# A conditioned state-space block: split first-chunk products, a new order of turn 0, and b2 added with the residual

**Trace summary.** The page is one execution under the profiler, slowest core; times in us unless marked ns, Lnnn a source line. Parts: engine busy times, 40 slices in busy tenths (PEclk is TensorE's granted clock), DMA queues, the critical chain, the costliest instruction groups (busy, mean ns, idle before and its releaser), DMA issues.

```text
span 102.8 us, 2051 instructions
## 1 busy us (share of the span) xinstructions
PE 97.7 (95%) x662; PEld 84.1 (82%) x662; DVE 76.6 (74%) x300; ACT 54.4 (53%) x121; POOL 66.1 (64%) x119
## 2 busy tenths in 40 slices
PE   5999999999999999999988999999999999999990
PEld 5896689696777989896968897989698988888880
DVE  5299978898999887799697949955984489807072
ACT  0612927892565274845954495469527362373600
POOL 2986496838994999588999897889789234000000
PEclk9999999999999999999999999999999999999999
DMA  1578990000000000200200020002001100020202
GB/s 29 153 226 233 258 357 26 6 0 3 0 0 0 0 13 0 102 0 0 102 0 0 6 102 0 0 23 85 0 0 64 38 0 0 10 102 0 102 26 77
DMA packets 4536, 5.51 MB, mean 54 GB/s; under 512 B 871, under 2 KB 2349, under 8 KB 4526
## 3 DMA queue, kind: packets, MB, share of 16 engines
q1 hardware_dynamic: 4108, 5.18, 15.5%
q10 hardware_dynamic: 290, 0.20, 0.8%
q0 software_dynamic: 128, 0.00, 0.1%
HBM read 3.29 MB, written 2.10 MB: 52 GB/s over the span
## 4 chain that ended last, share of the span: by engine, by line
PE 48%; POOL 24%; DVE 14%; issue 5%; ACT 5%; POOLq 0%; DVEq 0%
PE p_y L1024 16%; POOL rstd L287 8%; PE p_h L989 5%; PE p_t L873 5%; PE p_h L993 4%; PE p_h L990 4%; POOL skip_part L310 4%; ACT n L774 3%; POOL w L355 3%; POOL x_shifted L302 2%; PE p_bc L877 2%; DVE w_part L622 2%; DVE w L646 2%; DVE raw_stats L453 2%; POOL var_eps L281 2%
## 5 line engine op out<-in xcount | busy, mean ns | idle before, releaser
L799 ACT ACTIVATE h<-p_h,b_col 128x512 f32<-128x512 f32 x32 | 21.6, 687 | 24.2 <-PE p_h L993 21.3
L1024 PE MATMUL p_y<-w_sb,h 128*128 128x128 f32 x232 | 30.5, 276 | 0.0
L1024 PEld LDWEIGHTS p_y<-w_sb,h 128*128 128x128 f32 x232 | 28.2, 192 | 0.6 <-ACT h L799 0.3
L287 POOL TENSOR_TENSOR rstd<-var_eps,minus_half 128x4 f32<-128x4 f32 x16 | 16.7, 1045 | 0.3
L774 ACT ACTIVATE n<-x_sb,norm_bias,rstd 128x128 f32<-128x128 f32 x32 | 13.2, 487 | 4.4 <-POOL norm_bias L292 4.4
L989 PE MATMUL p_h<-v_hi,w_lo 128*128 128x512 f32 x28 | 12.3, 441 | 0.0
L993 PE MATMUL p_h<-v_lo,w_hi 128*128 128x512 f32 x28 | 11.1, 398 | 0.2 <-DVE v_lo L655 0.2
L990 PE MATMUL p_h<-v_hi,w_hi 128*128 128x512 f32 x28 | 11.0, 394 | 0.0
L596 DVE TENSOR_TENSOR z<-p_bc,shift_state 128x128 f32<-128x128 f32 x15 | 4.3, 286 | 8.2 <-PE p_bc L925 4.2
L355 POOL TENSOR_TENSOR w<-w_part,shift 128x512 f32<-128x512 f32 x5 | 6.4, 1289 | 4.6 <-DVE w_part L622 4.6
L319 POOL TENSOR_TENSOR skip<-skip_part,x_shifted 128x512 f32<-128x512 f32 x6 | 7.9, 1316 | 2.0 <-DVE w L646 1.3
(11 more groups left out here) (223 smaller groups left out, 203.4 us busy)
## 6 DMA issues: line engine op xcount, KB each, us to landing
x_sb<-in_x_dram SPq DMA_DIRECT2D x8, 256.0 KB, 5.0
out_dram<-y SPq DMA_DIRECT2D x7, 256.0 KB, 2.0
w_sb<-in_L_cond_W_dram SPq DMA_DIRECT2D x2, 256.0 KB, 5.2
wmod<-in_L_cond_Wm_dram SPq DMA_DIRECT2D x1, 256.0 KB, 3.4
out_dram<-y SPq DMA_DIRECT2D x4, 64.0 KB, 1.6
wmod<-in_L_cond_Wm_dram ACTq DMA_DIRECT2D x1, 128.0 KB, 2.5
wmod<-in_L_cond_Wc_dram SPq DMA_DIRECT2D x1, 128.0 KB, 3.6
cond_sb<-in_cond_dram ACTq DMA_DIRECT2D x1, 64.0 KB, 1.9
```

Source lines behind the costliest of these rows:

```text
L287: pool.tensor_tensor(rstd[k][:, c, :], var_eps[k][:, c, :], minus_half[:, :], ALU.pow) \
L799: nc.scalar.activation(h[:, c % 2, f, :], p_h[f % 2][:, :], ACT.Gelu_apprx_tanh, bias=b1_col[:, f:f + 1]).then_inc(h_ready, 1)
L1024: ins = pe.matmul(ff_bank[:, j * D:(j + 1) * D], h[:, c % 2, f, j * NB:(j + 1) * NB], w2_sb[:, f, :], start=False, stop=ends)
```

**Timings so far.**

- median of 3 runs: 104.92 us (104.81 to 105.0)
- the profiled execution, its own time: 104.53 us
- its span in the profile: 102.8 us
- TensorE busy: 97.7 us (95%)
- VectorE busy: 76.6 us (74%)
- GpSimd busy: 66.1 us (64%)
- ScalarE busy: 54.4 us (53%)

**Task.**

```python
mod = t @ Wm + bm
shift_a, scale_a, gate_a, shift_ff, scale_ff, gate_ff = jnp.split(mod, 6, axis=-1)
y_mod = _ln(y) * (1 + scale_a[:, None]) + shift_a[:, None]
a_y = _s5(y_mod, ...)          # a complex state of 32 per row, carried over the steps
y = y + gate_a[:, None] * a_y
cond = t @ Wc + bc
scale_c, shift_c = jnp.split(cond, 2, axis=-1)
y_norm = _ln(y) * (1 + scale_c[:, None]) + shift_c[:, None]
y_mod = y_norm * (1 + scale_ff[:, None]) + shift_ff[:, None]
h = jax.nn.gelu(y_mod @ W1 + b1)     # 128 -> 512
ff_y = h @ W2 + b2                   # 512 -> 128
return y + gate_ff[:, None] * ff_y
```

**Patch.**

- Chunk 0's w1 products are made of the split parts as in the other chunks; the order of the three is now high by high, low part of w1, low part of v. GpSimd makes the low part of w1 first, before the tables of the skip, and VectorE makes the low part of v of chunk 0.
- In turn 0 several calls trade places on GpSimd, VectorE, ScalarE and TensorE.
- The product that adds b2 goes away. GpSimd makes `ff_shift` = gate_ff * b2 once, and `y1_ff` = y1 + ff_shift is made for each chunk, by VectorE for chunks 0 to 3 and by GpSimd for chunks 4 to 7. The residual of y2 is then y1_ff.
- D and b2 come into all partitions by a broadcast DMA, where D was spread by a product with ones and b2 was split into two rows.

The diff, cut to its core:

```diff
+RESIDUAL_BY_VECTOR = 4
...
+            sp.dma_start(d_rows[:, :], D_diag.rearrange("(o n) -> o n", o=1).broadcast_to([128, D])).then_inc(d_landed, 16)
             sp.dma_start(w1_sb[:, :], W1).then_inc(w1_landed, 16)
             sp.dma_start(w2_sb[:, :, :], W2.rearrange("(f k) d -> k f d", k=D)).then_inc(w2_landed, 16)
-            for row in (0, 32):
-                sp.dma_start(b2_rows[row:row + 1, :], b2.rearrange("(o n) -> o n", o=1)).then_inc(b2_landed, 16)
+            sp.dma_start(b2_rows[:, :], b2.rearrange("(o n) -> o n", o=1).broadcast_to([128, D])).then_inc(b2_landed, 16)
...
 GpSimd
+            def residual_with_bias(c):
+                pool.wait_ge(ff_shift_ready, 1)
+                pool.wait_ge(y1_ready, c + 1)
+                pool.tensor_tensor(steps(y1_ff[:, c, :]), steps(y1[:, c, :]), over_steps(ff_shift), ALU.add) \
+                    .then_inc(residual_ready, 1)
+            def shift_of_ff():
+                pool.wait_ge(b2_landed, 16)
+                pool.tensor_tensor(ff_shift[:, :], gate_ff[:, :], b2_rows[:, :], ALU.mult).then_inc(ff_shift_ready, 1)
...
-            pool.memset(ones_r[:, :].bitcast(F32), 1.0)
-            pool.memset(b2_split[:, :].bitcast(F32), 0.0).then_inc(ones_r_ready, 1)
...
             pool.wait_ge(w_ready, 1)
+            low_w1()
             skip_tables()
+            shift_of_ff()
             shift_x(2)
-            low_w1()
             rstd_of(0, 3)
+            rstd_of(1, 1)
             scale_skip(2)
-            rstd_of(1, 1)
-            pool.wait_ge(w_ready, 2)
             add_skip(2)
+            shift_x(3)
             rstd_of(0, 4)
-            shift_x(3)
+            rstd_of(1, 2)
             scale_skip(3)
-            rstd_of(1, 2)
             add_skip(3)
...
+                if RESIDUAL_BY_VECTOR <= i < NC - 1:
+                    residual_with_bias(i)
+                if i == NC - 2:
+                    residual_with_bias(NC - 1)
 VectorE
-            dve.scalar_tensor_tensor(c_minus_q_im, num_re, ratio_im, t2, ALU.mult, ALU.subtract).then_inc(q_ready, 1)
-            dve.scalar_tensor_tensor(c_q_re, num_re, ratio_re, t1, ALU.mult, ALU.add).then_inc(q_ready, 1)
-
             def multiply_by_q():
                 by_copy = [R, 2, R]
+                dve.scalar_tensor_tensor(c_minus_q_im, num_re, ratio_im, t2, ALU.mult, ALU.subtract).then_inc(q_ready, 1)
+                dve.scalar_tensor_tensor(c_q_re, num_re, ratio_re, t1, ALU.mult, ALU.add).then_inc(q_ready, 1)
...
-                dve.tensor_tensor(y2[:, c, :], ff_bank[:, :], y1[:, c, :], ALU.add).then_inc(y2_ready, 1)
+                dve.tensor_tensor(y2[:, c, :], ff_bank[:, :], y1_ff[:, c, :], ALU.add).then_inc(y2_ready, 1)
...
-            raw_stats_of(0, 1, [0, 1])
+            raw_stats_of(0, 1, [0])
             state(0, 0)
-            raw_stats_of(0, 1, [2, 3])
+            raw_stats_of(0, 1, [1, 2, 3])
             state(0, 1)
...
             state(1, 1)
+            low_v(0)
             scale_input(2)
-            split_b2()
...
             mean1(4)
+            gate_state(2)
             low_v(1)
-            gate_state(2)
             add_state(2)
             raw2(2)
             mean2(2)
+            residual_with_bias(0)
             state(3, 0)
...
                     state(i + 2, 0)
+                if i < RESIDUAL_BY_VECTOR:
+                    residual_with_bias(i)
                 if i >= 2 and i + 2 < NC:
                     state(i + 2, 1)
 ScalarE
-            nc.scalar.copy(d_rows[:, :], p_h[1][:, 2 * D:3 * D])
...
-            act.wait_ge(b2_landed, 32)
-            act.wait_ge(ones_r_ready, 1)
-            nc.scalar.copy(b2_split[0:1, :], b2_rows[0:1, :])
-            nc.scalar.copy(b2_hi[32:33, :], b2_rows[32:33, :]).then_inc(b2_hi_ready, 1)
...
             high_v(1)
-            norm1(4)
             for i in range(1, NC):
                 gelu(0, i)
                 gelu(1, i)
+                if i == 1:
+                    norm1(4)
 TensorE, hidden(f, c)
                 tile = slice(f * D, (f + 1) * D)
+                pe.matmul(p_h[f % 2][:, :], w1_hi[:, tile], hi, start=True, stop=False)
+                if c == 0 and f == 0:
+                    pe.wait_ge(w1_split, 1)
+                pe.matmul(p_h[f % 2][:, :], w1_lo[:, tile], hi, start=False, stop=False)
+                if f == 0:
+                    pe.wait_ge(v_lo_ready, c + 1)
+                pe.matmul(p_h[f % 2][:, :], w1_hi[:, tile], lo, start=False, stop=True).then_inc(w1_done, 1)
-                if c == 0:
-                    pe.matmul(p_h[f % 2][:, :], w1_sb[:, tile], v_first[:, :], start=True, stop=True) \
-                      .then_inc(w1_done, 1)
-                    return
-                pe.matmul(p_h[f % 2][:, :], w1_lo[:, tile], hi, start=True, stop=False)
-                pe.matmul(p_h[f % 2][:, :], w1_hi[:, tile], hi, start=False, stop=False)
...
-                    pe.matmul(ff_bank[:, part.start * D:part.stop * D].rearrange("p (s d) -> p s d", d=D), ones_r[:, :],
-                              b2_split[:, :].unsqueeze(1).to_broadcast([128, width, D]), start=True, stop=False)
...
-            pe.matmul(p_h[1][:, 2 * D:3 * D], ones[:, :], rows[:, 8 * D:9 * D], start=True, stop=True) \
-              .then_inc(mod_a_in_psum, 1)
...
             feed_forward(0, 0)
+            hidden(2, 0)
             state_carried(2)
-            hidden(2, 0)
             hidden(3, 0)
             turn_n(3)
             feed_forward(1, 0)
+            state_outputs(2)
             turn_w(1)
             feed_forward(2, 0)
-            state_outputs(2)
             feed_forward(3, 0)
...
-                if i == 1:
+                if i <= 2:
                     turn_n(i + 3)
                     feed_forward(2, i)
                     turn_w(i + 1)
```

More of the change, by code:

```diff
@@ L58, in conditioned_s5_block @@
         wmod = sb("wmod", [D, 8 * D])
-        rows = sb("rows", [128, 9 * D])
+        rows = sb("rows", [128, 8 * D])
         ones = sb("ones", [128, 128])
@@ L74, in conditioned_s5_block @@
         w2_sb = sb("w2_sb", [D, NF, D])
[L75 to L78, removed]
+        b2_rows = sb("b2_rows", [128, D])
         scale1T = sb("scale1T", [D, NB])
@@ L139, in conditioned_s5_block @@
         w = sb("w", [NB, RING, CW])
-        v_first = sb("v_first", [D, CW])
         v_hi = sb("v_hi", [D, RING, CW], F32R)
@@ L143, in conditioned_s5_block @@
         h = sb("h", [D, 2, NF, CW])
+        ff_shift = sb("ff_shift", [NB, D])
+        y1_ff = sb("y1_ff", [NB, NC, CW])
         y2 = sb("y2", [NB, NC, CW])
@@ L171, in conditioned_s5_block @@
         const_chain, ident_ready = sem("const_chain"), sem("ident_ready")
-        ones_ready, ones_r_ready, signs_ready = sem("ones_ready"), sem("ones_r_ready"), sem("signs_ready")
+        ones_ready, signs_ready = sem("ones_ready"), sem("signs_ready")
         rows_zeroed = sem("rows_zeroed")
@@ L192, in conditioned_s5_block @@
         w1_hi_ready, w1_split = sem("w1_hi_ready"), sem("w1_split")
-        b2_hi_ready, b2_split_ready = sem("b2_hi_ready"), sem("b2_split_ready")
         raw_ready, stats_ready = [sem("raw1_ready"), sem("raw2_ready")], [sem("stats1_ready"), sem("stats2_ready")]
@@ L206, in conditioned_s5_block @@
         w1_done, h_ready, w2_done = sem("w1_done"), sem("h_ready"), sem("w2_done")
+        ff_shift_ready, residual_ready = sem("ff_shift_ready"), sem("residual_ready")
         gated_ff_ready, y2_ready, stored = sem("gated_ff_ready"), sem("y2_ready"), sem("stored")
@@ L361, in low_w1 @@
                     .then_inc(w1_split, 1)
+            def shift_of_ff():
+                pool.wait_ge(b2_landed, 16)
+                pool.tensor_tensor(ff_shift[:, :], gate_ff[:, :], b2_rows[:, :], ALU.mult).then_inc(ff_shift_ready, 1)
             def skip_tables():
                 pool.wait_ge(skip_parts_ready, 1)
+                pool.wait_ge(d_landed, 16)
                 pool.tensor_tensor(gate_d[:, :], gate_a[:, :], d_rows[:, :], ALU.mult).then_inc(table_chain, 1)
@@ L372, in _ @@
             pool.wait_ge(rows_zeroed, 1)
-            pool.dma_start(rows[0:1, 8 * D:9 * D], D_diag.rearrange("(o n) -> o n", o=1)).then_inc(d_landed, 16)
             pool.dma_start(rows[0:1, 6 * D:8 * D], bc.rearrange("(o n) -> o n", o=1)).then_inc(bc_landed, 16)
@@ L575, in multiply_by_q @@
                                          c_q[0:R, 0:1], other_q[:, :, :], ALU.mult, ALU.add).then_inc(q_table_ready, 1)
[L577 to L580, removed]
             def scale_input(c):
@@ L662, in add_ff, with residual_with_bias @@
                    .then_inc(gated_ff_ready, 1)
+                dve.wait_ge(residual_ready, c + 1)
                 dve.wait_ge(gated_ff_ready, c + 1)
-                dve.tensor_tensor(y2[:, c, :], ff_bank[:, :], y1[:, c, :], ALU.add).then_inc(y2_ready, 1)
+                dve.tensor_tensor(y2[:, c, :], ff_bank[:, :], y1_ff[:, c, :], ALU.add).then_inc(y2_ready, 1)
+            def residual_with_bias(c):
```

(56 more changed lines are left out.)

**Outcome.** Slower: a run takes 2.4% more time than it did.

The changed kernel took 107.53 us (median of 4 runs, 107.35 to 108.01) against 104.96 us of the kernel before beside it: ratio 1.0245, 95% interval 1.020 to 1.029. It is slower by about 2.5%. The profiled execution took 107.35 us with a span of 105.6 us.

The account below looks back on a forecast made before the run. The prediction took TensorE to set the pace from 23 us on: 104.9 us, less 2.5 us of TensorE work removed, plus 0.5 us for waits exposed by the added operations, gives 102.9 us, range 101.7 to 104.2 us.

Parts of the forecast that it names:

- The new order of turn 0 helps the w of chunk 1: Turn 0: low part of w1 and second rstd come earlier, which helps the w of chunk 1; no size given.
- TensorE sets the pace and loses work worth 2.5 us: From 23 us on, time taken from TensorE comes off the end if helpers keep up; 2.5 us saved.
- 1.9 us was reckoned: b2 products removed from TensorE: 1.6 us over seven chunks, and 0.3 us for four narrow ones in the last.
- the 0.6 us counted for them: Chunk 0's w1 products: twelve split ones take 2.8 us instead of 3.4 us in full float32, 0.6 us less.
- The added operations cost 0.5 us of waits: Five VectorE operations at 0.69 us and four GpSimd sums at about 1.27 us expose 0.5 us of waits.
- GpSimd's sums lie late: GpSimd's four added sums, about 1.27 us each, lie late, where it has room.
- The way to end slower: VectorE full up to 55 us, 105.8 us: VectorE is the real limit up to 55 us; its five operations, 3.4 us, all show: 105.8 us; chance of slower 0.08.

**Why the prediction was wrong.**

The forecast was 102.9 us, faster; measured were 107.53 us, slower than the 104.96 us before. The main cause is that the new order of GpSimd's calls in turn 0, with the wait for the w of chunk 1 gone, put three of GpSimd's 512-column operations beside the four VectorE operations that make that w (the output of the second normalisation, which TensorE transposes next). In the profiled execution these four took 4.07 us instead of 1.14, TensorE stood still for 2.32 us, and its next 16 w2 products took 3.35 us instead of 1.79 at half the granted clock. This order alone, in the kernel before, made it 107.17 us against 104.76 us; the one wait put back into the changed kernel made it 105.23 us. The stand-still is the part that is shown to cost the time: three of the four executions with this order alone had a mean granted clock of 1.000 and took 106.86 to 107.17 us all the same.

- *The new order of turn 0 helps the w of chunk 1.* This is the step that failed. The w did start earlier, at 31.27 us instead of 32.01, and ended 2.2 us later, at 35.34 instead of 33.15 us. The prediction counted when the inputs are ready, and took each operation at its duration in the trace whatever the other engine does at the time. It named the earlier low part of w1 and the earlier rstd, and said nothing of the wait that went with them, nor of what GpSimd runs once that wait is gone.
- *TensorE sets the pace and loses work worth 2.5 us.* Some of this work was not there to save, and the time follows only in part. From one start to the next, the b2 products of the kernel before take 2.2 us, where 1.9 us was reckoned (the four narrow ones 0.40 us instead of 0.3). But the twelve split products of chunk 0 take 3.51 us, where the full float32 ones took 3.54: the 0.6 us counted for them is not there, as the first product of each group takes 0.32 to 0.42 us to the next start and not 0.23. With the wait put back, chunk 1's first w1 product starts 0.96 us earlier than in the kernel before, and the b2 product's 0.23 us shows late: from chunk 5 to chunk 6 the first w1 products lie 8.98 us apart, where they lay 9.22 us apart. Even with the wait put back and all sums with b2 left out it is 103.75 us, 1.0 us gained. In the middle chunks GpSimd hands out the w's, and TensorE waits for them: 2.4 us in all with the wait put back, 1.4 us with the sums left out too, 0.6 us before. The w of chunk 2 comes late there, as VectorE's scaling of that chunk now runs beside GpSimd's addition of the skip: it took 1.75 us with the wait put back and 1.49 us without the sums, where it took 0.69 us before.
- *The added operations cost 0.5 us of waits.* Mis-sized. The eight sums cost 1.48 us where the wait is put back (105.23 against 103.75 us) and 0.7 to 0.9 us in the order of the change (107.53 against 106.6 us). GpSimd's sums lie late, as was said, but three of them ran beside VectorE's w of chunk 7, which took 4.03 us instead of 1.14; between chunks 6 and 7 that goes with a lag of 0.24 us.
- *The way to end slower: VectorE full up to 55 us, 105.8 us.* The side was right, the reason a lesser one. With no sums at all the kernel still took 106.6 us.

The kernel before showed the collision already. Its five operations of VectorE that scale the normalised chunk (512 columns, both inputs in SBUF) had a mean of 1032 ns, and took between 0.68 and 1.53 us each, where eight others of 512 columns with one input in PSUM had 685:

```profile
L588 DVE TENSOR_TENSOR uT<-p_t,scale1T 128x512 f32<-128x512 f32 x8 | 5.5, 685 | 0.3 <-PE p_t L873 0.2
...
L622 DVE TENSOR_TENSOR w_part<-n,scale 128x512 f32<-128x512 f32 x5 | 5.2, 1032 | 0.7 <-ACT n L784 0.7
```

And a wait of 1.32 us of GpSimd on VectorE's w, ahead of an addition that doesn't read w, was in the timeline. Both together could have warned that these two engines get in each other's way, and that this wait keeps them apart.

**What to carry to other kernels.**

A semaphore wait through which no data passes may keep two engines off the same resource; before it is dropped, look at what the waiting engine would run then, and beside what. When one form of operation has a mean well above others of its size, find what ran beside the long ones before adding more of them. Work taken from the busiest engine counts only in those turns in which no other engine hands it its input late.

**What the runs showed of the hardware.**

VectorE and GpSimd took turns by whole operations. In turn 0 of the changed kernel GpSimd's three operations of 512 columns ended at 32.40, 33.93 and 35.20 us; three of VectorE's four w operations of 128 columns took 1.27 to 1.35 us and ended at 32.54, 34.08 and 35.34 us, 0.14 to 0.15 us behind each. The fourth fell between two of GpSimd's and took 0.34 us, as all twelve did in the kernel before (343 to 352 ns). The Trainium skill, SBUF — State Buffer, sections "Who interferes with whom" and "Summary: rules for kernel authors", says that a VectorE instruction with two inputs in SBUF contends with a GpSimd instruction that reads SBUF, and that the one that comes second is blocked until the first is done. The traces agree: 4.07 us for four operations beside three of GpSimd's, against 1.14 us. It goes both ways; a GpSimd operation that comes during one of VectorE's sums is held too (timeline of GpSimd, changed kernel; this form took 200 ns elsewhere):

```profile
52.52 0.58 POOL L291 TENSOR_TENSOR norm_bias<-neg_mean,rstd 128x4 f32<-128x4 f32 x1
```

VectorE's operations with one input in PSUM are not held. None of the 46 such operations of 512 columns took over 0.70 us in the changed kernel, while the five of `w_part`, with both inputs in SBUF, took 0.68 to 1.64 us. The addition of y1 ran from 46.89 us in 0.69 us while GpSimd had a 1.28 us operation from 45.98 us. That the number of SBUF inputs decides is read from such rows; no run varied it alone.

In the profiled executions of three kernels (the changed one, the one without the sums, and the one with GpSimd's order alone) a stand-still of TensorE of 2.1 to 2.3 us was followed by some 3 us at the lower granted clock (0.50 from 36 to 38 us and 0.65 from 38 to 40 us in the changed kernel), and there 16 products took 1.56 us more. Other executions show no low clock. With GpSimd's order alone three executions of four had a mean granted clock of 1.000 and took 106.86 to 107.17 us, and the one at 0.984 took 108.07 us. In the changed kernel the one at 1.000 took 108.01 us and the three at 0.981 to 0.984 took 107.35 to 107.53 us. What the low clock adds at the end stays open.
